# VectorE adds the bias to expert tile 0 ahead of the two normalisations of x, and to tile 1 behind them

## The chip, the cores and the metric

The program runs on one core of a Trainium2 chip. The core has five engines with their own instruction streams, which meet only at semaphores: TensorE (PE in the profile, its weight loads PEld), VectorE (DVE), ScalarE (ACT), GpSimd (POOL) and SyncE (SP), the last of which only starts transfers here. The metric is the device time of one execution in microseconds (us), lower is better.

## The reference

One block of a transformer on x of 8 batches of 2048 tokens, 256 wide, all in float32:

```python
h = layernorm(x) * (1 + ca) + sa
x = x + ga * attention(h)            # one head of 256, rotary q and k, softmax over 2048 keys
h = layernorm(x) * (1 + cb) + sb
x = x + gb * ffn(h)                  # 8 experts, each token goes to the best of them
```

The six gates and shifts come from a small product per batch. In `ffn` a router of two layers scores the 8 experts, the token goes to the one with the highest score (the first of equals), and `ffn(h) = h @ expert_W[e] + expert_b[e]`. A token is multiplied with one expert only.

## The kernel before

A step handles one pair of token tiles (256 tokens) of one batch; there are 8 steps in a batch and 64 in all, and some tail work after them. In a step the kernel overlaps four stages that belong to different tokens:

- A (steps of all batches but the last): for the next batch, normalise x (`moments_a`, `apply_a`), turn it on TensorE (`turn_a`), and project k, q and v from it.
- B: the attention of this pair. It has two query tiles. Per tile there are scores for four banks of 512 keys (`score`, L1434), maxima (`max_bank`, L1000), exponentials on ScalarE (L736), turning of the probabilities (`turn_prob`, L1511), their split into a high and a low part (L744 on ScalarE, `prob_low`, L1011, on VectorE), and the products with v (`weigh`, L1525). The scores of the first tile of the next pair are made ahead, at the end of the step (`score_ahead`).
- C: for the pair before, the second normalisation, the router (`route` on VectorE, ending in L1084, whose result `hot` names the expert of each token), and the place of each token in its expert's list (`rank` on TensorE, L1558 to L1572, and `rank` on VectorE, L1089 to L1101). The rows are then scattered to lists in memory.
- D (from step 6 on, so 58 steps): two full tiles of 128 tokens of one expert each, fetched from these lists. TensorE turns them and multiplies them with the expert's matrix (`expert`, L1595, tile 0 into bank S1, tile 1 into bank S2), VectorE adds the expert's bias (`expert_out(g, u)`, L1151, which writes `y`), GpSimd multiplies with the gate and adds x (`gate_rows`, L566 and L569), and the rows are stored.

Every product of float32 operands is made as three products of high and low parts, which is why TensorE has so many matmuls and why VectorE subtracts a high part so often.

The order on each engine is the order in which `step` is written for it: no scheduler moves anything. A wait stands in front of the instruction that needs it and holds up everything behind it on that engine. On TensorE the place in question is the sequence expert 0, expert 1, `rank`, then `score_ahead(g, 1)` and `score_ahead(g, 2)`, which write new scores into S1 and S2. Each waits until VectorE has read the expert sum out of the bank:

```python
if g.D and 0 < k <= FULL:
    pe.wait_ge(d_y, FULL * g.nD + k)
```

On VectorE the place is between `route` and `rank`. `apply_a` is two tensor_scalar instructions of 128x256 at L938, from `xa` to `xa`; `expert_out` is one tensor_tensor per tile. Steps with both A and D are steps 6 to 55, 50 of them. Seven of these are the last steps of their batches (`g.split`): there VectorE also splits the k and v of the next batch (L989, L995). The 8 steps of the last batch have D but no A, so no `apply_a`.

Of the kernel before, what the change touches and what calls it, by code (L numbers as in the profile page):

```python
# [68 lines left out]
def some(count):  # L69

    return not isinstance(count, int) or count > 0
# [54 lines left out]
def adaln_block(nc, x, wq, wk, wv, wo, w1, b1, w2, b2, expert_W, expert_b, c, wmod, cos_t, sin_t, out):  # L126
    ctx = ExitStack()
    with ctx:
# [755 lines left out]
        def _(dve):  # L884
# [86 lines left out]
            def trig_k(p, odd=0, buffers=1):  # L971
                trig(p, odd, buffers, k_proj, proj_a[odd][0], q_rotated, p, k_trig)

            def trig_q(p, odd=0, buffers=1):
                trig(p, odd, buffers, q_proj, proj_a[odd][1], k_staged, p + 1, q_trig)

            def gate_v(p, iA, bA, odd=0):

                dve.wait_ge(ga_in, 16 * (bA + 1))
                dve.wait_ge(v_proj, p + 1)  # L980
                dve.tensor_tensor(v_stage[:, bass.ds(2 * iA, 2), :],
                                  proj_a[odd][2][:, :].rearrange("p (t d) -> p t d", t=2),
                                  ga_row[:, :].unsqueeze(1).to_broadcast([P, 2, DIM]), ALU.mult).then_inc(v_staged, 1)
# [8 lines left out]
            def split_v(b, k):  # L992
                dve.wait_ge(v_high, KB * b + k + 1)
                ks = slice(KPB * k, KPB * (k + 1))
                dve.tensor_tensor(vl[:, ks, :], v_stage[:, ks, :], vh[:, ks, :].bitcast(F32), ALU.subtract  # L995
                                  ).then_inc(v_split, 1)
# [12 lines left out]
            def prob_low(n, u, k):  # L1009
                dve.wait_ge(p_high, KB * (2 * n + u) + k + 1)  # L1010
                dve.tensor_tensor(ptl[:, k % 2, :], W[k % 2][:, :], pth[:, k % 2, :].bitcast(F32), ALU.subtract  # L1011
                                  ).then_inc(p_low, 1)
# [14 lines left out]
            def moments_c(nC):  # L1027
                dve.wait_ge(x1_done, 2 * (nC + 1))
                ln_moments(x1, statsC, mvC, rstdC, c_stats, c_mean, c_var, nC)

            def apply_c(nC, bC):
                if some(nC):
                    for u in range(2):
                        dve.wait_ge(scattered[u], 16 * nC)
                    dve.wait_ge(c_turned, nC)
                else:
                    dve.wait_ge(s_gated, 32)
                dve.wait_ge(cb_in, 32 * (bC + 1))
                number = row[:, :, ID].bitcast(I32)
                dve.tensor_scalar(number, number, float(PAIR), None, ALU.add)  # L1040
                for u in range(2):
                    last = dve.scalar_tensor_tensor(out=row[:, u, Z], in0=x1[:, u, :], scalar=mvC[:, u, 0:1],
                                                    in1=cb_row[:, :], op0=ALU.subtract, op1=ALU.mult)
                last.then_inc(c_scaled, 1)
                dve.wait_ge(c_rstd, nC + 1)
                dve.wait_ge(c_scaled, nC + 1)
                for u in range(2):
                    last = dve.scalar_tensor_tensor(out=row[:, u, Z], in0=row[:, u, Z], scalar=rstdC[:, u:u + 1],
                                                    in1=sb_row[:, :], op0=ALU.mult, op1=ALU.add)
                last.then_inc(c_z, 1)  # L1050
# [9 lines left out]
            def route(nC):  # L1060

                dve.wait_ge(logits_sum, nC + 1)
                at = ROUTE * nC
                wide = [P, 2, EXPERTS]
                sums = M[:, 0:4 * EXPERTS].rearrange("p (t e) -> p t e", t=2)
                dve.tensor_tensor(logits[:, :, :], sums[:, :, 0:EXPERTS],
                                  b2_row[:, :].unsqueeze(1).to_broadcast(wide), ALU.add).then_inc(routed, 1)
                dve.wait_ge(routed, at + 1)
                dve.tensor_tensor(logits[:, :, :], logits[:, :, :], sums[:, :, EXPERTS:], ALU.add).then_inc(routed, 1)
                dve.wait_ge(routed, at + 2)  # L1070
                dve.tensor_reduce(best[:, :], logits[:, :, :], AX_X, ALU.max).then_inc(routed, 1)
                dve.wait_ge(routed, at + 3)
                dve.tensor_tensor(cand[:, :, :], logits[:, :, :], best[:, :].unsqueeze(2).to_broadcast(wide), ALU.is_ge
                                  ).then_inc(routed, 1)
                dve.wait_ge(routed, at + 4)
                dve.tensor_tensor(wanted[:, :, :], cand[:, :, :], descend[:, :].unsqueeze(1).to_broadcast(wide),
                                  ALU.mult).then_inc(routed, 1)
                dve.wait_ge(routed, at + 5)
                dve.tensor_reduce(first_best[:, :], wanted[:, :, :], AX_X, ALU.max).then_inc(routed, 1)
                if some(nC):  # L1080
                    dve.wait_ge(rank_sum, nC)
                dve.wait_ge(routed, at + 6)
                first = first_best[:, :].unsqueeze(2).to_broadcast(wide)
                dve.tensor_tensor(hot[:, :, :], wanted[:, :, :], first, ALU.is_equal).then_inc(hot_ready, 1)  # L1084
# [63 lines left out]
            def expert_out(g, u):  # L1148
                dve.wait_ge(bias_in[u], 16 * (g.nD + 1))
                dve.wait_ge(d_sum, FULL * g.nD + u + 1)  # L1150
                dve.tensor_tensor(y[:, u, :], summed_d[u][:, 0:DIM], y[:, u, :], ALU.add).then_inc(d_y, 1)  # L1151
# [100 lines left out]
            def step(g):  # L1252

                if g.C:
                    moments_c(g.nC)
                if g.A:
                    trig_k(g.nA)
                if g.B:
                    prob_low(g.n, 0, 0)
                    prob_low(g.n, 0, 1)  # L1260
                if g.C:
                    apply_c(g.nC, g.bC)
                if g.A:
                    trig_q(g.nA)
                    gate_v(g.nA, g.i, g.bA)
                if g.B and g.first:
                    split_v(g.b, 2)
                    split_v(g.b, 3)
                if g.B:
                    prob_low(g.n, 0, 2)  # L1270
                    prob_low(g.n, 0, 3)
                if g.C:
                    low_c(g.nC)
                if g.B:
                    for k in range(KB):
                        max_bank(g.n, 1, k)
                    negate_max(g.n, 1)
                if g.A:
                    moments_a(g.nA + 1)
                if g.B:  # L1280
                    denominator(g.n, 0)
                    residual(g.n, 0)

                if g.B:
                    prob_low(g.n, 1, 0)
                    prob_low(g.n, 1, 1)
                if g.D:
                    for u in range(FULL):
                        low_d(g, u)
                if g.ahead:  # L1290
                    max_bank(g.n + 1, 0, 0)
                if g.split:
                    split_k(g.b + 1, 2)
                if g.B:
                    prob_low(g.n, 1, 2)
                if g.C:
                    route(g.nC)
                if g.A:
                    apply_a(g.nA + 1)
                if g.D:  # L1300
                    expert_out(g, 0)
                    expert_out(g, 1)
                if not g.ahead:
                    levels()
                if g.C:
                    rank(g.nC)
                if g.B:
                    prob_low(g.n, 1, 3)
                if not g.ahead:
                    candidates()  # L1310
                    pick_last(0)
                if g.split:
                    split_k(g.b + 1, 3)
                if g.ahead:
                    for k in range(1, KB):
                        if g.split and k == KB - 1:
                            split_v(g.b + 1, 0)
                        max_bank(g.n + 1, 0, k)
                    negate_max(g.n + 1, 0)
                if g.pick:  # L1320
                    pick(g.nC, g.nP, FULL, g.nA + 1 if g.A else 0)
                if g.B:
                    denominator(g.n, 1)
                if g.split:
                    split_v(g.b + 1, 1)
                if g.B:
                    residual(g.n, 1)
# [486 lines left out]
```

## Time and profile before

| | |
|---|---|
| median of 3 runs | 2364.62 us (2364.5 to 2365.11) |
| profiled execution | 2366.72 us, of which the span is 2365.0 us |
| TensorE busy | 2277.8 us, 96% of the span |
| VectorE busy | 1769.9 us, 75% |
| ScalarE busy | 1018.7 us, 43% |
| GpSimd busy | 977.9 us, 41% |
| granted TensorE clock, mean | 0.988 |
| one step of a middle batch, start to start | 34.98 us |

The busy time counts instructions from start to end, and matmuls overlap, so 96% says that TensorE seldom stands still, not that it does its most. The granted clock is the share of the full TensorE clock that the chip allowed; it reads 1.00 in each of six stretches of 30 to 150 us between 450 and 2130 us. A step's length is the distance between the same instruction in two neighbouring steps (1022.05 and 1057.03 us).

### The profile page before, as it was taken

The numbers are of one execution on the slowest core, as the hardware profiler recorded it, in microseconds if no ns is written. First come the engines' busy times: TensorE is split into PE (matmuls) and PEld (weight loads), VectorE is DVE, ScalarE is ACT, GpSimd is POOL, SyncE is SP. The second block draws the span as 40 slices with busy tenths as digits, with TensorE's granted clock in tenths as the row PEclk, the third lists the DMA queues.
The fourth block names the chain that finished last, engine by engine and source line by source line (L and its number), as shares of the span: only waits on it lengthen the run. The fifth ranks groups of instructions, "written<-read, shape, count | busy, mean of one in ns | idle before, by whom it ended". The sixth has DMA issues, their size and how long they took to land.

```text
span 2365.0 us, 54471 instructions
## 1 busy us (share of the span) xinstructions
PE 2277.8 (96%) x16695; PEld 2108.0 (89%) x16695; DVE 1769.9 (75%) x4824; ACT 1018.7 (43%) x2265; POOL 977.9 (41%) x1112
## 2 busy tenths in 40 slices
PE   7899999999999999999999999999999999999985
PEld 6799999999899999999989999899999999899974
DVE  6866778777877778777787777877777777866665
ACT  2344454434534445444454444444354343544430
POOL 4322344434534435433453444443453443533325
PEclk9999999999999999999999999999999999999987
DMA  6212223323323323323323322322323322322225
GB/s 215 79 59 71 68 83 126 94 81 116 98 89 117 103 74 119 108 79 108 113 73 117 115 82 95 119 90 91 116 85 101 117 85 88 111 93 88 89 94 163
DMA packets 138769, 237.35 MB, mean 100 GB/s; under 512 B 16144, under 2 KB 91536, under 8 KB 138624
## 3 DMA queue, kind: packets, MB, share of 16 engines
q1 hardware_dynamic: 114000, 153.34, 21.6%
q0 software_dynamic: 16560, 67.51, 8.0%
q10 hardware_dynamic: 8064, 14.68, 1.6%
q8 instruction: 76, 1.25, 0.2%
q14 instruction: 69, 0.57, 0.1%
HBM read 148.01 MB, written 87.47 MB: 100 GB/s over the span
## 4 chain that ended last, share of the span: by engine, by line
PE 80%; DVE 12%; issue 3%; ACT 3%; DMA 1%; POOL 0%; DVEq 0%; POOLq 0%; ACTq 0%; SPq 0%
PE S L1434 38%; PE O L1525 26%; PE W L1511 8%; PE M L1442 2%; PE M L1434 2%; ACT pth L744 1%; DVE ptl L1011 1%; PE S L1576 1%; DVE xa L938 1%; DVE kl L989 1%; DVE bank_max L1000 1%; DVE y L1151 1%; DVE turned_x L968 1%; PE M L1549 1%; PE S L1595 1%
## 5 line engine op out<-in xcount | busy, mean ns | idle before, releaser
L1525 PE MATMUL O<-vh,pth 128*128 128x256 f32 x2048 | 586.2, 286 | 9.5 <-DVE ptl L1011 9.5
L1525 PE MATMUL O<-vh,ptl 128*128 128x256 f32 x2048 | 575.6, 281 | 0.0
L1525 PE MATMUL O<-vl,pth 128*128 128x256 f32 x2048 | 574.4, 280 | 0.0
L744 ACT ACTIVATE pth<-W 128x512 fp32r<-128x512 f32 x512 | 293.1, 603 | 540.6 <-PE W L1511 536.6
L1000 DVE TENSOR_REDUCE bank_max<-S 128x1 f32<-128x512 f32 x512 | 341.7, 684 | 141.9 <-PE S L1434 141.8
L1434 PE MATMUL S<-kh,qh 128*128 128x512 f32 x1024 | 428.5, 418 | 16.0 <-DVE y L1151 13.1
L1011 DVE TENSOR_TENSOR ptl<-W,pth 128x512 fp32r<-128x512 f32 x512 | 336.5, 684 | 141.6 <-ACT pth L744 140.4
L1434 PE MATMUL S<-kh,ql 128*128 128x512 f32 x1024 | 406.3, 397 | 0.0
L1434 PE MATMUL S<-kl,qh 128*128 128x512 f32 x1024 | 405.7, 396 | 0.0
L1525 PEld LDWEIGHTS O<-vh,pth 128*128 128x128 f32 x2048 | 386.6, 189 | 19.2 <-DVE ptl L1011 13.1
L736 ACT ACTIVATE prob<-S,neg_max 128x512 f32<-128x512 f32 x512 | 345.2, 687 | 132.9 <-DVE neg_max L1006 132.9
L1525 PEld LDWEIGHTS O<-vl,pth 128*128 128x128 f32 x2048 | 386.7, 189 | 6.4
L1525 PEld LDWEIGHTS O<-vh,ptl 128*128 128x128 f32 x2048 | 385.4, 188 | 0.0
L1511 PE MATMUL W<-ident,prob 128*128 128x128 f32 x2048 | 290.2, 274 | 3.1 <-ACT prob L736 3.1
L1434 PEld LDWEIGHTS S<-kh,qh 128*128 128x128 f32 x1024 | 193.3, 189 | 56.6 <-issue 12.5
L1511 PEld LDWEIGHTS W<-ident,prob 128*128 128x128 f32 x2048 | 231.0, 141 | 3.5 <-issue 3.5
L1434 PEld LDWEIGHTS S<-kh,ql 128*128 128x128 f32 x1024 | 192.9, 188 | 46.0
L532 POOL TENSOR_TENSOR ql<-q_in,qh 128x512 fp32r<-128x512 f32 x65 | 84.9, 1306 | 343.9 <-ACT qh L713 341.2
L1434 PEld LDWEIGHTS S<-kl,qh 128*128 128x128 f32 x1024 | 194.4, 190 | 35.2
L566 POOL TENSOR_TENSOR y<-y,taken_rows 128x256 f32<-128x256 f32 x116 | 83.1, 738 | 301.7 <-DVE y L1151 301.7
L683 ACT ACTIVATE hmod<-M,colA 128x256 f32<-128x256 f32 x122 | 62.3, 561 | 275.1 <-PE M L1442 275.1
L968 DVE TENSOR_TENSOR turned_x<-S,cs 128x512 f32<-128x512 f32 x240 | 154.1, 683 | 15.2 <-PE S L1434 11.3
(290 smaller groups left out, 4599.8 us busy)
## 6 DMA issues: line engine op xcount, KB each, us to landing
taken_rows<-expert_rows SPq DMA_DIRECT2D x116, 386.0 KB, 3.4
q_in<-q_rotated SPq DMA_DIRECT2D x64, 256.0 KB
x<-in_x SPq DMA_DIRECT2D x64, 256.0 KB, 3.2
xa<-in_x SPq DMA_DIRECT2D x61, 256.0 KB
y<-in_expert_b SPq DMA_DIRECT2D x116, 128.0 KB, 3.5
q_rotated<-q_rot ACTq DMA_DIRECT2D x56, 256.0 KB, 2.5
cs<-cos_table SPq DMA_DIRECT2D x61, 128.0 KB, 2.5
cs<-sin_table SPq DMA_DIRECT2D x61, 128.0 KB, 2.9
```

The source lines that it names most:

```text
L532: pool.tensor_tensor(low, whole, high.bitcast(F32), ALU.subtract).then_inc(low_sem, 1)
L566: pool.tensor_tensor(y[:, u, :], y[:, u, :], taken_rows[:, u, G], ALU.mult).then_inc(d_gated, 1)
L683: last = act.activation(dst[:, ch, :], src(ch), ACT.Identity, bias=col[:, 2 + ch:3 + ch], scale=col[:, ch:ch + 1])
L736: act.activation(prob[:, k * BANK:(k + 1) * BANK], S[k][:, :], ACT.Exp, bias=neg_max[:, u:u + 1], accum_out=bank_sum[:, u, k:k + 1]).then_ ...
L744: act.activation(pth[:, k % 2, :], W[k % 2][:, :], ACT.Copy).then_inc(p_high, 1)
L968: last = dve.tensor_tensor(r[:, :, :], half, table, ALU.mult)
L1000: dve.tensor_reduce(bank_max[:, u, k:k + 1], S[k][:, :], AX_X, ALU.max).then_inc(maxed, 1)
L1011: dve.tensor_tensor(ptl[:, k % 2, :], W[k % 2][:, :], pth[:, k % 2, :].bitcast(F32), ALU.subtract).then_inc(p_low, 1)
L1434: last = pe.matmul(out_, l_, r_, start=k == 0, stop=k == n - 1)
L1442: last = pe.transpose(bank_[:, ch * PAIR + u * P:ch * PAIR + (u + 1) * P], src[:, u, ch * P:(ch + 1) * P], ident[:, :])
L1511: last = pe.transpose(W[k % 2][:, j * P:(j + 1) * P], prob[:, at:at + P], ident[:, :])
L1525: last = pe.matmul(O[:, 0:DIM], l_[:, k % 2, js], r_[:, t, :], start=(k == 0 and j == 0 and l_ is pth and r_ is vh), stop=(k == KB - 1 and ...
```

## The change

In VectorE's step the call for tile 0 moves up over `apply_a`. Nothing else is edited; the instructions are the same ones, and so are their waits.

```diff
                 if g.C:
                     route(g.nC)
+                if g.D:
+                    expert_out(g, 0)
                 if g.A:
                     apply_a(g.nA + 1)
                 if g.D:
-                    expert_out(g, 0)
                     expert_out(g, 1)
                 if not g.ahead:
                     levels()
```

VectorE's instructions in a step with A and D, around the router's end (`hot`), the normalisation (`xa`), the bias (`y`, from banks S1 and S2) and the first of the ranking (`cand`):

```order
 L1079 TENSOR_REDUCE first_best<-wanted 128x2 [waits route_step]
 L1084 TENSOR_TENSOR hot<-wanted,first_best 128x16 [waits route_step,rank_sum]
-L938 TENSOR_SCALAR xa<-xa,mvA,rstdA 128x256 [waits a_rstd]
-L938 TENSOR_SCALAR xa<-xa,mvA,rstdA 128x256
 L1151 TENSOR_TENSOR y<-S1,y 128x256 [waits d_sum,bias_in0]
+L938 TENSOR_SCALAR xa<-xa,mvA,rstdA 128x256 [waits a_rstd]
+L938 TENSOR_SCALAR xa<-xa,mvA,rstdA 128x256
 L1151 TENSOR_TENSOR y<-S2,y 128x256 [waits d_sum,bias_in1]
 L1089 TENSOR_TENSOR cand<-M,hot 128x16 [waits rank_sum]
```

One instruction changed its place with two; this is so in each of the 50 steps with A and D, and the steps of the last batch read as before, since nothing stands between `hot` and `y` there.

TensorE's instructions behind the ranking in the same steps, with the two waits for `y` (`d_y`); before and now they are the same, up to a line number that is one higher:

```order
L1572 MATMUL M<-seen,eights 128x8
L1488 REGISTER_ALU [waits d_y]
L1434 MATMUL S1<-kh,qh 128x512 [waits exped]
L1434 MATMUL S1<-kl,qh 128x512
L1434 MATMUL S1<-kh,ql 128x512
L1434 MATMUL S1<-kh,qh 128x512
L1434 MATMUL S1<-kl,qh 128x512
L1434 MATMUL S1<-kh,ql 128x512
L1488 REGISTER_ALU [waits d_y]
L1434 MATMUL S2<-kh,qh 128x512 [waits exped]
L1434 MATMUL S2<-kl,qh 128x512
```

Nothing moved here; the first wait is for tile 0, the second, six matmuls later, for tile 1.

## Rows read from the trace of the kernel before

**Rows 1.** The page: the chain that ended last, its shares by engine
```profile
PE 80%; DVE 12%; issue 3%; ACT 3%; DMA 1%; POOL 0%; DVEq 0%; POOLq 0%; ACTq 0%; SPq 0%
```
**Rows 2.** Waits of PE: us in total, times, longest
```profile
PE S L1434 <- DVE y L1151: 13.1, 50, 0.5
PE O L1525 <- DVE ptl L1011: 9.5, 9, 2.6
...
PE M L1558 <- DVE hot L1084: 3.3, 7, 0.5
```
**Rows 3.** Timeline of DVE, a middle step: start, duration, instruction, idle before
```profile
1022.15 0.73 DVE L938 TENSOR_SCALAR xa<-xa,mvA,rstdA 128x256 f32<-128x256 f32 x2
1022.79 0.74 DVE L1151 TENSOR_TENSOR y<-S,y 128x256 f32<-128x256 f32 x2
...
1023.54 0.51 DVE L1091 TENSOR_TENSOR hot<-hot 128x8 bf16<-128x8 bf16 x1
```
**Rows 4.** Timeline of PE, the same step, behind the ranking
```profile
1022.98 0.17 PE L1572 MATMUL M<-seen,eights 128*128 128x8 bf16 x1
1023.34 0.49 PE L1434 MATMUL S<-kh,qh 128*128 128x512 f32 x1 [0.19 <-DVE y L1151]
...
1024.85 0.39 PE L1434 MATMUL S<-kh,qh 128*128 128x512 f32 x1
```
**Rows 5.** Timeline of PE, a step of the last batch
```profile
2107.02 0.17 PE L1572 MATMUL M<-seen,eights 128*128 128x8 bf16 x1
2107.05 0.47 PE L1434 MATMUL S<-kh,qh 128*128 128x512 f32 x1
```
**Rows 6.** Timeline of DVE, the same step of the last batch
```profile
2106.31 0.42 DVE L1151 TENSOR_TENSOR y<-S,y 128x256 f32<-128x256 f32 x1
2106.97 0.42 DVE L1151 TENSOR_TENSOR y<-S,y 128x256 f32<-128x256 f32 x1 [0.24 <-PE S L1595]
...
2107.40 0.23 DVE L1091 TENSOR_TENSOR hot<-hot 128x8 bf16<-128x8 bf16 x1
```
**Rows 7.** Timelines of DVE and POOL, setting up the first batch
```profile
39.77 1.14 DVE L938 TENSOR_SCALAR y<-y,mvA,rstdA 128x256 f32<-128x256 f32 x2
...
39.99 0.76 POOL L547 TENSOR_TENSOR q_rot<-turned_x 128x256 f32<-128x256 f32 x1 [0.52 <-DVE turned_x L968]
```
**Rows 8.** Timeline of POOL, the middle step
```profile
1023.29 1.43 POOL L566 TENSOR_TENSOR y<-y,taken_rows 128x256 f32<-128x256 f32 x2 [5.49 <-DVE y L1151]
1024.68 1.43 POOL L569 TENSOR_TENSOR y<-y,taken_rows 128x256 f32<-128x256 f32 x2
...
1028.71 1.29 POOL L532 TENSOR_TENSOR hxl<-hmod,hxh 128x512 fp32r<-128x512 f32 x1
```
**Rows 9.** Timeline of DVE, the middle step's end and the next one's start
```profile
1028.29 0.69 DVE L1000 TENSOR_REDUCE bank_max<-S 128x1 f32<-128x512 f32 x1 [1.15 <-PE S L1434]
...
1029.71 0.34 DVE L1124 TENSOR_TENSOR turned_x<-pending,top 128x32 f32<-128x32 f32 x1
...
1033.53 1.29 DVE L968 TENSOR_TENSOR turned_x<-S,cs 128x512 f32<-128x512 f32 x2 [0.27 <-PE S L1434]
1034.74 1.27 DVE L1011 TENSOR_TENSOR ptl<-W,pth 128x512 fp32r<-128x512 f32 x2
```
**Rows 10.** Timeline of PE, the first product with v behind them
```profile
1036.09 0.28 PE L1525 MATMUL O<-vh,pth 128*128 128x256 f32 x1
```
**Rows 11.** Timeline of PE, a batch's last step and the next one
```profile
1199.14 0.50 PE L1434 MATMUL S<-kh,qh 128*128 128x512 f32 x1 [0.50 <-DVE y L1151]
...
1213.08 0.39 PE L1525 MATMUL O<-vh,pth 128*128 128x256 f32 x1 [0.87 <-DVE ptl L1011]
```
**Rows 12.** Timeline of DVE over the same two steps
```profile
1193.11 0.76 DVE L1144 TENSOR_TENSOR hdl<-S,hdh 128x256 fp32r<-128x256 f32 x2 [1.30 <-ACT hdh L689]
...
1205.94 1.10 DVE L1124 TENSOR_TENSOR turned_x<-pending,top 128x32 f32<-128x32 f32 x1
...
1226.77 0.48 DVE L1024 SCALAR_TENSOR_TENSOR x<-O,inv_sum,x 128x256 f32<-128x256 f32 x1 [0.29 <-PE O L1525]
```

## The prediction

> **What bounds the kernel now.** I read the chain of waits first, since it says which engine the end follows: TensorE holds 80% of it, VectorE 12% [rows 1]. So time comes back only where TensorE stands still. The waits of TensorE say where that is: the longest in total is for `y` of L1151, 13.1 us in 50 waits [rows 2], and 50 is the number of steps with both A and D, so each such step has one. The timelines of one middle step then show how it comes about. VectorE does `apply_a` first, two instructions in 0.73 us from 1022.15, then both bias additions from 1022.79, 0.74 us for two and so 0.42 for one, the second 0.32 or 0.33 behind the first [rows 3]. TensorE's ranking issues its last matmul at 1022.98, and the scores into bank S1 start at 1023.34 with 0.19 us of idle put down to `y` [rows 4]. `y` of tile 0 ended at 1022.79 + 0.42 = 1023.21, and TensorE woke 0.13 us behind that.
>
> The idle time is not all of the loss. Matmuls overlap: in the last batch, where nothing waits here, the scores start 0.03 us behind the start of the ranking's last matmul [rows 5]; here 1023.34 - 1022.98 = 0.36. The loss is 0.33 us for an idle time of 0.19, 0.14 more per wait.
>
> **The change part by part.** Nothing is added or removed: two instructions of 0.73 us together go behind one of 0.42. Times below count from the start of the ranking's last matmul.
>
> *The wait for tile 0.* The last batch runs VectorE in the new order already, with `y` right behind the router. There the first `y` starts at 2106.31 - 2107.02 = -0.71 [rows 5, 6]; it would end at -0.29 and TensorE could know it at -0.16. The scores need it at 0.03. So the whole loss of the wait goes, with 0.2 us to spare. Over the 50 steps: 13.1 + 50 x 0.14 = 20.1 us.
>
> *What does not come through: the last step of a batch.* Seven of the 50 waits are in steps where the next batch's k and v are split; there the idle time is 0.50 us [rows 11], seven other waits for `hot` stand ahead of it [rows 2], and TensorE is held up again at 1213.08, 0.87 us, for `ptl` [rows 11]. On VectorE I find no wait for another engine between 1193.11 and 1226.77 [rows 12]: in that stretch it is the bound, and a TensorE that arrives earlier at 1213.08 only waits longer. So 7 x (0.50 + 0.14) = 4.5 us stays where it is, and 20.1 - 4.5 = 15.6 us is left, from 43 steps (0.36 each).
>
> *What the moved normalisation costs.* In the old order GpSimd stands idle during `apply_a`: its first product waits for `y` and starts 0.50 us behind it, 1023.29 - 1022.79 [rows 3, 8]. In the new order that product of 0.73 us starts at -0.71 + 0.50 = -0.21, while `apply_a` starts at -0.71 + 0.33 = -0.38. The set-up of the first batch has the same meeting: GpSimd starts a tensor_tensor 0.22 us into the two instructions of L938, and they take 1.14 us and not 0.73 [rows 7]. I take these 0.41 us; the bounds are 0 (no hold) and 0.73 (a whole GpSimd instruction, half of 1.43, rows 8). `apply_a` then ends at 0.76, `y` of tile 1 runs from 0.67 to 1.09 and is known at 1.22. The scores into S2 start 1024.85 - 1023.34 = 1.51 behind those into S1 [rows 4], at 1.54. So 0.3 us covers it; without this cover, or beyond it, each 0.1 us would cost 43 x 0.1 = 4.3 us.
>
> The Trainium skill, SBUF — State Buffer, section Who interferes with whom, speaks against the change: a VectorE tensor_scalar in a two-port mode and a GpSimd instruction take one port pair as a lock, and the later of the two is blocked for the whole of the other. Rows 7 agree that the pair is held up; but a full block and then a full run would end `apply_a` 0.17 us later than they show. By it the sum would be about 1 us smaller, as an estimate, through the split steps alone.
>
> *What else VectorE does late.* `rank` starts some 0.4 us later, but its first small bfloat16 instruction gets back about 0.3: 0.51 us with GpSimd's products beside it, 0.23 in the last batch, where it falls between them [rows 3, 6]. Behind that `max_bank` waits 1.15 us for TensorE [rows 9], so in a middle step the delay is gone by then. In the seven split steps VectorE has no such pause, and what it loses there is real: between 0 and 0.41 us each, and I take 0.1, since the long L1124 there (1.10 us at 1205.94 against 0.34 in a middle step, rows 9 and 12) seems to stand until GpSimd is done and would swallow most of a small delay. 7 x 0.1 = 0.7 us.
>
> *What GpSimd does late.* Its second product must now wait for `y` of tile 1: 0.67 + 0.50 = 1.17, and with three instructions of 0.72 it ends at 3.3. Before, it ended its second pair at 1024.68 + 1.43 - 1022.98 = 3.13. So the scatters and the subtraction of 1028.71 behind it come 0.2 us later, while TensorE is 0.33 earlier: 0.53 later as TensorE sees it. L1124 of VectorE ends with that subtraction, at 1030.05 against 1030.00 [rows 8, 9], so VectorE's tail of the step slips by as much. Two covers take it: the 0.27 us for which L968 waits for TensorE [rows 9], and from the end of the first `ptl`, 1034.74 + 0.68, to its product at 1036.09 [rows 9, 10], 0.67 us. Together 0.9 against 0.53. This is what is late next, with some 0.3 us to spare.
>
> The sum: -15.6 + 0.7 = -14.9 us. The profiled execution took 2366.72 us, so it would take 2351.8; the median shown is 2.1 us (0.09%) below that execution, and so the forecast for the median is 2364.62 - 14.9 = 2349.7 us.
>
> **The rivals.**
>
> *The split steps keep their share.* If the end of such a step follows TensorE after all, all 20.1 us come: 2344.5. For it: VectorE's chain of 33 us is read from a few rows, and TensorE's wait of 0.87 is shorter than the stretch. Against it: TensorE already waits three times there.
>
> *Half of the gain is taken back at the next wait.* GpSimd or VectorE slips by 0.2 us more than I have, and `ptl` of the next step is late for TensorE. At 0.18 us per step, 43 x 0.18 = 7.7 us go: 2357.4. For it: the cover left is 0.3 us and was 0.9. Against it: each piece of the slip has a row.
>
> *No change.* `y` of tile 0 can't start at once because its expert sum isn't ready, or something else holds TensorE at the same place: 2364.6. Against it: rows 5 and 6 show this order at work.
>
> *Slower: TensorE waits for tile 1.* The place is the second wait for `d_y`. Its price begins when `y` of tile 1 is known past 1.54, and the kernel is slower than before once that is past 1.54 + 0.33 = 1.87, so when `apply_a` takes 0.65 us more than the 1.14 of rows 7: 1.8 us. Two whole GpSimd instructions in its way, 0.73 + 1.43 = 2.16, would do it: known at 2.24, 0.37 us lost per step beyond the gain, 43 x 0.37 = 16 us, 2380.6. For it: the 0.83 us of cover has never been tried. Against it: GpSimd has one instruction to run until `y` of tile 1 is there.
>
> **How the numbers follow.** A measurement of this kernel can tell about 0.2%, 4.7 us, from no change. My forecast has 0.70 and by itself 2347 to 2353, from the bounds of the split steps and of the wait. All 20 us: 0.10. Half taken back: 0.10, of which 0.03 ends within 0.2%. No change: 0.05. Slower: 0.05. So faster 0.70 + 0.10 + 0.07 = 0.87, same 0.08, slower 0.05. The range takes in the case of all 20 us at its lower end and half taken back at its upper: 2344 to 2358.
>
> **What would show it.** The waits of TensorE for `y` of L1151 should be gone from the middle steps, and the scores should start 0.03 us behind the ranking; L938 should take about 1.1 us for two, and a middle step 34.98 - 0.36 = 34.6 us. TensorE's wait for `ptl` in the step behind a split step should grow from 0.87 to about 1.5 us. I am wrong if waits for `y` stay (then for tile 1), or if a new wait for `ptl` appears in the middle steps.

## The result and the profile after

The median fell from 2364.56 us to **2348.14 us** (4 runs, 2347.9 to 2350.89); the ratio is 0.9932 with an interval of [0.992, 0.9944]. The profiled execution took 2350.89 us, its span 2348.0. From the `hot` of step 6 to that of step 56, the 50 steps with A and D, the timelines give 1760.89 us before and 1744.37 after: 16.5 us less. So the whole difference lies in these steps.

Line numbers of the changed kernel are one higher from L1303 on: the scores are L1435, the last matmul of the ranking L1573, the products with v L1526. First the chain that ended last, its shares by engine (TensorE held 80% of it before), and then TensorE's waits (us in total, times, longest):

```profile
PE 87%; DVE 8%; issue 2%; ACT 2%; DMA 1%; POOL 0%; DVEq 0%; POOLq 0%; ACTq 0%; SPq 0%
```

```profile
PE O L1526 <- DVE ptl L1011: 9.2, 9, 2.6
...
PE S L1435 <- DVE kl L989: 4.4, 8, 0.6
...
PE M L1559 <- DVE hot L1084: 3.4, 7, 0.5
```

The 13.1 us for `y` at the head of [rows 2] are gone, from all 50 steps. A wait that was not in that list has come: 4.4 us for `kl`.

The middle step, VectorE's timeline (start, duration, instruction, idle before), which answers to [rows 3, 9]:

```profile
1015.88 0.17 DVE L1084 TENSOR_TENSOR hot<-wanted,first_best 128x16 bf16<-128x16 f32 x1
1016.06 0.42 DVE L1151 TENSOR_TENSOR y<-S,y 128x256 f32<-128x256 f32 x1
1016.40 1.15 DVE L938 TENSOR_SCALAR xa<-xa,mvA,rstdA 128x256 f32<-128x256 f32 x2
1017.47 0.41 DVE L1151 TENSOR_TENSOR y<-S,y 128x256 f32<-128x256 f32 x1
...
1017.88 0.15 DVE L1091 TENSOR_TENSOR hot<-hot 128x8 bf16<-128x8 bf16 x1
...
1021.71 0.69 DVE L1000 TENSOR_REDUCE bank_max<-S 128x1 f32<-128x512 f32 x1 [1.13 <-PE S L1435]
...
1023.13 0.83 DVE L1124 TENSOR_TENSOR turned_x<-pending,top 128x32 f32<-128x32 f32 x1
...
1027.29 1.29 DVE L968 TENSOR_TENSOR turned_x<-S,cs 128x512 f32<-128x512 f32 x2
1028.50 1.28 DVE L1011 TENSOR_TENSOR ptl<-W,pth 128x512 fp32r<-128x512 f32 x2
```

TensorE in the same step, answering to [rows 4, 10]:

```profile
1016.76 0.17 PE L1573 MATMUL M<-seen,eights 128*128 128x8 bf16 x1
1016.79 0.47 PE L1435 MATMUL S<-kh,qh 128*128 128x512 f32 x1
...
1018.27 0.40 PE L1435 MATMUL S<-kh,qh 128*128 128x512 f32 x1
...
1029.51 0.28 PE L1526 MATMUL O<-vh,pth 128*128 128x256 f32 x1
```

And GpSimd, answering to [rows 8]:

```profile
1016.56 0.84 POOL L566 TENSOR_TENSOR y<-y,taken_rows 128x256 f32<-128x256 f32 x1 [4.95 <-DVE y L1151]
1017.96 0.73 POOL L566 TENSOR_TENSOR y<-y,taken_rows 128x256 f32<-128x256 f32 x1 [0.56 <-DVE y L1151]
1018.65 1.43 POOL L569 TENSOR_TENSOR y<-y,taken_rows 128x256 f32<-128x256 f32 x2
...
1022.60 1.30 POOL L532 TENSOR_TENSOR hxl<-hmod,hxh 128x512 fp32r<-128x512 f32 x1
```

The scores start 0.03 us behind the ranking (1016.79 - 1016.76) and wait for nothing; before it was 0.36 [rows 4]. `apply_a` takes 1.15 us instead of 0.73, since GpSimd's first product starts 0.16 us into it. L1091 has shrunk from 0.51 to 0.15. L1124 has grown from 0.34 to 0.83: it ends at 1023.96, with GpSimd's subtraction (1023.90). The first `ptl` ends at 1028.50 + 0.68 = 1029.18, 0.33 us ahead of its product; before it was 0.67 [rows 9, 10]. VectorE's busy time rose from 1769.9 to 1790.6 us (20.9 more for L938, 20.0 more for L1124, 19.2 less for L1091), and the kernel is faster.

The split step of the same batch, TensorE, answering to [rows 11]:

```profile
1194.45 0.50 PE L1435 MATMUL S<-kh,qh 128*128 128x512 f32 x1 [0.60 <-DVE kl L989]
...
1204.98 0.39 PE L1526 MATMUL O<-vh,pth 128*128 128x256 f32 x1 [0.83 <-DVE ptl L1011]
```

and VectorE there, answering to [rows 12]:

```profile
1184.95 0.76 DVE L1144 TENSOR_TENSOR hdl<-S,hdh 128x256 fp32r<-128x256 f32 x2 [1.29 <-ACT hdh L689]
...
1193.18 1.21 DVE L989 TENSOR_TENSOR kl<-k_stage,kh 128x1024 fp32r<-128x1024 f32 x1
...
1218.66 0.48 DVE L1024 SCALAR_TENSOR_TENSOR x<-O,inv_sum,x 128x256 f32<-128x256 f32 x1 [0.27 <-PE O L1526]
```

The first scores of the next batch need the `kl` that ends at 1193.18 + 1.21 = 1194.39; TensorE is there 0.60 us early. VectorE's stretch without a wait took 33.66 us before (1226.77 - 1193.11) and takes 33.71 now.

Where in a step the time is, seen from TensorE: the mean start of five landmarks behind the first score matmul, over the middle steps of each timeline (35 before, 36 in the others), in us. The last column is the step. The last four kernels are experiments of the next section.

| kernel | scores into S3, behind the turn of `xa` | first product with v | `row` is turned | next ranking | next first score |
|---|---|---|---|---|---|
| before | 3.26 | 12.75 | 16.45 | 34.28 | 34.98 |
| after | 3.24 | 12.72 | 16.41 | 34.24 | 34.59 |
| product gated late | 3.24 | 12.74 | 16.51 | 34.37 | 34.71 |
| both tiles ahead | 3.34 | 12.82 | 16.58 | 34.43 | 34.78 |
| one maximum ahead of tile 1 | 3.34 | 12.86 | 16.60 | 34.45 | 34.79 |
| one maximum behind tile 1 | 3.24 | 12.75 | 16.48 | 34.33 | 34.68 |

Of the 0.39 us by which a step is shorter, 0.35 come at the wait itself (34.98 - 34.28 = 0.70 against 34.59 - 34.24 = 0.35) and 0.04 along the step: half of that at the score matmul that was woken (0.33 us to the next start before, 0.31 now), the rest in small parts up to the next ranking.

### The profile page after: what moved, and what is told of

Read it like the earlier page. It is cut to its first block, busy times and chain, and to the rows that moved or that the text cites. A ratio compares the mean times of both kernels' runs of the same rounds, so it can differ in the third digit from the quotient of the medians.

```text
span 2348.0 us, 54471 instructions
## 1 busy us (share of the span) xinstructions
PE 2267.3 (97%) x16695; PEld 2101.3 (89%) x16695; DVE 1790.6 (76%) x4824; ACT 1018.3 (43%) x2265; POOL 983.2 (42%) x1112
## 4 chain that ended last, share of the span: by engine, by line
PE 87%; DVE 8%; issue 2%; ACT 2%; DMA 1%; POOL 0%; DVEq 0%; POOLq 0%; ACTq 0%; SPq 0%
PE S L1435 38%; PE O L1526 29%; PE W L1512 9%; PE S L1596 3%; PE M L1443 2%; PE M L1435 2%; DVE kl L989 1%; PE S L1577 1%; DVE bank_max L1000 1%; DVE ptl L1011 1%; DVE turned_x L968 1%; PE M L1550 1%; DVE vl L995 0%; DVE turned_x L1124 0%; PE M L1549 0%
## 5 line engine op out<-in xcount | busy, mean ns | idle before, releaser
L1526 PE MATMUL O<-vh,pth 128*128 128x256 f32 x2048 | 586.4, 286 | 9.2 <-DVE ptl L1011 9.2
L1526 PE MATMUL O<-vh,ptl 128*128 128x256 f32 x2048 | 575.5, 281 | 0.0
L1526 PE MATMUL O<-vl,pth 128*128 128x256 f32 x2048 | 574.4, 280 | 0.0
L1435 PE MATMUL S<-kh,qh 128*128 128x512 f32 x1024 | 427.5, 417 | 7.3 <-DVE kl L989 4.4
L1435 PE MATMUL S<-kh,ql 128*128 128x512 f32 x1024 | 406.1, 397 | 0.0
L1435 PE MATMUL S<-kl,qh 128*128 128x512 f32 x1024 | 405.2, 396 | 0.0
L1526 PEld LDWEIGHTS O<-vh,pth 128*128 128x128 f32 x2048 | 386.7, 189 | 18.9 <-DVE ptl L1011 12.9
L1526 PEld LDWEIGHTS O<-vl,pth 128*128 128x128 f32 x2048 | 386.7, 189 | 6.4
L1526 PEld LDWEIGHTS O<-vh,ptl 128*128 128x128 f32 x2048 | 385.3, 188 | 0.0
L1435 PEld LDWEIGHTS S<-kh,qh 128*128 128x128 f32 x1024 | 193.1, 189 | 45.8 <-DVE kl L989 6.9
L1435 PEld LDWEIGHTS S<-kh,ql 128*128 128x128 f32 x1024 | 192.8, 188 | 45.6
L1435 PEld LDWEIGHTS S<-kl,qh 128*128 128x128 f32 x1024 | 194.3, 190 | 34.5
L566 POOL TENSOR_TENSOR y<-y,taken_rows 128x256 f32<-128x256 f32 x116 | 88.6, 766 | 302.6 <-DVE y L1151 302.6
L968 DVE TENSOR_TENSOR turned_x<-S,cs 128x512 f32<-128x512 f32 x240 | 154.2, 684 | 9.7 <-issue 3.3
```

The source lines that it names most:

```text
L566: pool.tensor_tensor(y[:, u, :], y[:, u, :], taken_rows[:, u, G], ALU.mult).then_inc(d_gated, 1)
L968: last = dve.tensor_tensor(r[:, :, :], half, table, ALU.mult)
L1435: last = pe.matmul(out_, l_, r_, start=k == 0, stop=k == n - 1)
L1526: last = pe.matmul(O[:, 0:DIM], l_[:, k % 2, js], r_[:, t, :], start=(k == 0 and j == 0 and l_ is pth and r_ is vh), stop=(k == KB - 1 and ...
```

## Experiments

Line numbers in their rows are shifted by up to four; the tiles' names tell which instruction it is. Each kernel was timed four times or more beside the kernel before on the same chip, which took 2365.05 to 2365.67 us in the median there; so what is said against "the change alone", which ran on one of these chips, is good to some 0.6 us.

### The changed kernel again

> The changed kernel once more, on the chip of the next runs, as what they are compared with. Both theories: 2348 us, 16 us under the kernel before. A step of a middle batch is 34.58 us.

Measured: 2348.44 us (2347.26 to 2350.58), ratio 0.9927 [0.9914, 0.9941]. This is "the change alone" with which the others are compared.

### Which steps give the gain

The old order in the split steps alone, and the new order in the split steps alone:

```diff
-                if g.D:
+                if g.D and not g.split:
                     expert_out(g, 0)
                 if g.A:
                     apply_a(g.nA + 1)
+                    if g.split:
+                        expert_out(g, 0)
```

> New order in the 43 middle steps, old order in the seven last steps of a batch. My theory: in those seven VectorE is the bound, so the order gains nothing there and costs 0.08 us each through the held-up normalisation: 0 to 0.6 us faster than the changed kernel, 2347.5 to 2348.2; TensorE waits 0.50 us for y of tile 0 there again and no longer 0.60 us for kl. Rival: the seven steps bring their share, 7 x 0.64 = 4.5 us; then this kernel is 4.5 us slower than the changed one, 2352.7.

> New order in the seven last steps of a batch only, old order in the 43 middle steps. My theory: no gain, 0 to 0.6 us slower than the kernel before: 2364.5 to 2365.2. Rival (the seven steps bring their share): 4.5 us faster, 2360.

With the old order in the split steps: 2348.83 us (2347.18 to 2349.83), 0.9926 [0.9912, 0.9939]. With the new order only there: 2366.77 us, 1.0005 [0.9996, 1.0014]. The first is 0.4 us above the change alone, where 0 to 0.6 below it was expected, the second 1.1 us above the kernel before, where 0 to 0.6 was: differences that these runs can't tell apart. TensorE's waits, of the first kernel and then of the second:

```profile
PE S L1437 <- DVE y L1151: 3.5, 7, 0.5
...
PE S L1437 <- DVE kl L989: 0.2, 1, 0.2
```

```profile
PE S L1437 <- DVE y L1151: 9.3, 43, 0.5
PE S L1437 <- DVE kl L989: 4.3, 8, 0.6
```

The two waits of a split step are one: where `y` holds TensorE for 3.5 us, `kl` holds it for 0.2, and where `y` does not, `kl` does for 4.3. The 43 middle steps bring everything, the seven split steps nothing. That TensorE is simply held up by VectorE there is what the prediction said; that all 20 us come is refuted.

### What stretches the normalisation, and what it costs

First, GpSimd's product of tile 0 also waits for `y` of tile 1, so that it can't meet `apply_a`:

```diff
-                    pool.wait_ge(d_y, FULL * g.nD + u + 1)
+                    pool.wait_ge(d_y, FULL * (g.nD + 1))
```

> The changed kernel, but GpSimd's first product with the gate waits for y of tile 1 too, so that GpSimd stands still while VectorE normalises x. My theory: GpSimd's product is what stretches the two normalisations, so they take 0.73 us for two instead of 1.15 and y of tile 1 starts 0.41 us earlier; TensorE had 0.3 us to spare there already, so the middle steps stay at 34.58 us and the time at 2347 to 2349. Rival (the two normalisations are longer because they now follow a read of a score bank, whatever GpSimd does): they stay at 1.15 us.

Second, both bias additions ahead of `apply_a`:

```diff
                 if g.D:
                     expert_out(g, 0)
+                    expert_out(g, 1)
                 if g.A:
                     apply_a(g.nA + 1)
-                if g.D:
-                    expert_out(g, 1)
```

> Both bias additions ahead of the two normalisations. My theory: only the place of tile 0 matters, since tile 1 had 0.3 us to spare already; the normalisations still meet GpSimd's products and end at 1.5 us behind the start of the ranking's last matmul, where TensorE's turn needs them at 2.8: the middle steps stay at 34.58 us, the time is 2347 to 2349.5. Rival (part of the gain is still held up by tile 1, or the turn waits): a middle step is over 0.1 us shorter, or longer, 4 us or more either way.

The late gate: 2355.29 us (2351.64 to 2356.56), 0.995 [0.9936, 0.9963], 7 us slower than the change alone, where I expected no loss. A middle step of it on VectorE, GpSimd and TensorE:

```profile
1018.44 0.73 DVE L938 TENSOR_SCALAR xa<-xa,mvA,rstdA 128x256 f32<-128x256 f32 x2
...
1025.20 1.07 DVE L1124 TENSOR_TENSOR turned_x<-pending,top 128x32 f32<-128x32 f32 x1
...
1030.81 1.28 DVE L1011 TENSOR_TENSOR ptl<-W,pth 128x512 fp32r<-128x512 f32 x2
```

```profile
1019.57 1.44 POOL L566 TENSOR_TENSOR y<-y,taken_rows 128x256 f32<-128x256 f32 x2 [5.92 <-DVE y L1151]
...
1024.92 1.30 POOL L532 TENSOR_TENSOR hxl<-hmod,hxh 128x512 fp32r<-128x512 f32 x1
```

```profile
1031.47 0.28 PE L1435 MATMUL S<-wvh,hxl 128*128 128x256 f32 x1
1031.59 0.34 PE L1526 MATMUL O<-vh,pth 128*128 128x256 f32 x1
1031.77 0.28 PE L1526 MATMUL O<-vl,pth 128*128 128x256 f32 x1
```

The hardware part was right: without GpSimd's product beside it, `apply_a` takes 0.73 us again, so that product is what stretched it to 1.15. The price was not. Both products now run one after the other, so GpSimd's tail is later: its subtraction ends 8.31 us behind `hot` (1026.22 - 1017.91) and not 8.02 (1023.90 - 1015.88). L1124 ends with it, VectorE's chain to `ptl` is later by as much, and the first product starts 0.10 us behind the end of its `ptl` (1031.59 - 1030.81 - 0.68). The second one follows it by 0.18 us instead of 0.12, and so 0.28 behind `ptl`. In no middle step of any of these kernels does the second product start less than 0.27 us behind the end of `ptl`, also where the first starts only 0.05 behind it. So a step loses as soon as its first product starts less than some 0.16 us (0.28 - 0.12) behind `ptl`. No wait stands in the row; the loss shows only in the distances, and in the table as 16.51 against 16.41. It is 0.08 of the 0.12 us by which a middle step is longer. Behind the split steps a wait that can be seen has come, TensorE's for GpSimd's subtraction, 3.1 us in 6.

Both tiles ahead: 2361.29 us (2359.33 to 2363.88), 0.9984 [0.9975, 0.9993]; most of the gain is gone, and my expectation was wrong a second time; the rival, that the turn waits, held. VectorE, and then GpSimd:

```profile
1021.58 0.42 DVE L1151 TENSOR_TENSOR y<-S,y 128x256 f32<-128x256 f32 x1 [0.27 <-PE S L1595]
1021.92 1.15 DVE L938 TENSOR_SCALAR xa<-xa,mvA,rstdA 128x256 f32<-128x256 f32 x2
```

```profile
1025.42 1.06 POOL L589 DMA_INDIRECT expert_rows<-row,slot  x1 [1.06 <-DVE seen L1101]
...
1027.77 1.29 POOL L532 TENSOR_TENSOR hxl<-hmod,hxh 128x512 fp32r<-128x512 f32 x1
```

VectorE stands 0.27 us for the sum of tile 1, `apply_a` is stretched all the same, and everything behind it is late: the turn of `xa` (the 3.34 of the table), the ranking, and GpSimd's scatter, which waits for the ranking's `seen`. The subtraction ends 8.36 us behind `hot`. In the split steps it is worse: TensorE's wait for `kl` is 7.3 us in total, up to 1.0, and such a step is some 0.8 us longer, a middle step 0.19. So `apply_a` between the two additions fills a gap that VectorE has there anyway.

### How much later tile 1 may be

One useless maximum over 128x256 (it is never read) between `apply_a` and the addition for tile 1 in the 43 middle steps, and then three of them. They write to a tile `fill` of 128x4 that is new in these kernels:

```diff
                 if g.D:
+                    if g.A and not g.split:
+                        for k in range(1):
+                            dve.tensor_reduce(fill[:, k:k + 1], wkl[:, 0, :].bitcast(F32), AX_X, ALU.max)
                     expert_out(g, 1)
```

> The changed kernel with one useless tensor_reduce of 128x256 (about 0.41 us, 0.33 from start to start) between the normalisations and the bias of tile 1, in the 43 middle steps. My theory: the cover of 0.3 us ahead of the second scores, and a like one ahead of the first product with v of the next step, take nearly all of it: 0 to 0.1 us per step, 2348 to 2352. Rival (there is no cover, VectorE is the bound by now): 0.33 us per step, 14 us, 2362.

> As before with three such instructions, 1.0 us. My theory: y of tile 1 is known 0.7 us too late for the scores into S2, and each of the 43 middle steps is 0.6 to 0.75 us longer: 26 to 32 us more than the changed kernel, 2374 to 2380, slower than the kernel before; TensorE waits for y of L1151 ahead of S2. Rival (no cover): 1.0 us per step, 43 us, 2391.

One: 2356.62 us (2356.31 to 2357.96), 0.9965 [0.9951, 0.9978], 8.2 us above the change alone, between the two expectations. Three: 2385.72 us (2384.1 to 2387.71), 1.0087 [1.0074, 1.0101], 37 us above it, more than the 26 to 32 expected. TensorE's scores around S2 with one maximum, and its wait for `y` with three:

```profile
1018.81 0.40 PE L1439 MATMUL S<-kh,ql 128*128 128x512 f32 x1
1019.08 0.49 PE L1439 MATMUL S<-kh,qh 128*128 128x512 f32 x1
1019.41 0.40 PE L1439 MATMUL S<-kl,qh 128*128 128x512 f32 x1
```

```profile
PE S L1439 <- DVE y L1152: 21.5, 43, 0.7
```

The starts with one are 0.27 and 0.33 us apart; in a series that nothing holds up they are 0.23 or 0.24. So TensorE did wait for tile 1, about 0.04 us, and the woken matmul cost some 0.09 more: in the mean of the middle steps the 0.10 by which S3, next in the table, has moved (3.34). No row has an idle time, since the matmul before is shown as lasting 0.40 us, longer than the distance to the next. With three, 0.50 us of idle per step are shown and 37.3 / 43 = 0.87 are lost, 0.75 of them at S2 by the starts. This is the place of the prediction's slower rival, reached by other means.

A middle step with one maximum is 0.21 us longer than in the changed kernel. Behind the 0.10 at S2, some 0.05 come at the first product with v, and 0.05 in the twelve matmuls of the expert, which take 1.39 us from the first start to the last, against 1.34. That last part is not VectorE's delay: all four kernels with a maximum have it, wherever it stands, and also in the last batch, where no maximum runs. It comes with the tile `fill` or the code for it (which, and why, is not shown), and over 58 steps it is 58 x 0.05 = 2.9 us.

To tell whether GpSimd's late second product makes the loss at `ptl` or VectorE's own delay, the same maximum was put directly behind the addition, ahead of `rank`:

```diff
                     expert_out(g, 1)
+                if g.D and g.A and not g.split:
+                    for k in range(1):
+                        dve.tensor_reduce(fill[:, k:k + 1], wkl[:, 0, :].bitcast(F32), AX_X, ALU.max)
```

> The kernel after, and in the 43 middle steps one useless maximum over 128x256 on VectorE (result never read) directly behind the bias addition for tile 1, ahead of rank. With the same instruction ahead of that addition the time was 8.2 us above the kernel after. Theory: that price was paid by GpSimd, whose second product waits for y of tile 1 and whose products and additions then ended later against VectorE's pick. Here y of tile 1 and GpSimd come when they do in the kernel after, and VectorE's own 0.3 us are swallowed by the wait of max_bank for TensorE (some 1.1 us): 0 to 2 us more than the kernel after, 2348 to 2350.5, the middle step within 0.05 us of 34.58. Rival: VectorE's own delay is what cost 8 us, wherever in the step it stands (rank and what follows it come later): 2355 to 2357, and the middle step 34.75 or more.

Measured: 2353.41 us (2351.28 to 2354.51), 0.9951 [0.9938, 0.9965], 5 us above the change alone: between the theory and the rival, and in the range of neither. GpSimd's scatter shows a part of why:

```profile
1018.52 1.06 POOL L590 DMA_INDIRECT expert_rows<-row,slot  x1 [0.37 <-issue]
```

It starts 4.57 us behind `hot` (1013.95), against 4.37 in the changed kernel (1020.25 - 1015.88), though GpSimd's additions end 4.20 us behind it in both. It is `rank` that holds it up: the scatter starts 0.97 us behind the end of `seen` here (1017.55), in the kernel with both tiles ahead (1024.45) and in the next part's first (1025.24); in the changed kernel `seen` had ended 1.47 us earlier. So VectorE's delay is not swallowed by the wait of `max_bank`; it reaches VectorE again by way of GpSimd. The subtraction ends 8.21 us behind `hot`, and the step is 34.68 us in the mean, 0.09 longer, and 34.65 in most. But only 0.04 of these 0.09 lie at the first product with v; the other 0.05 are those of the expert's matmuls. Without them some 2 us are left of the 5, the upper end of what the theory gave: a delay of VectorE behind tile 1 costs little here.

### GpSimd's additions moved behind its subtraction

If the subtraction beside L1124 is what is late, it can be made early: the two additions of L569 go behind the scatters and the subtraction. They become a function of their own, `add_rows`. Alone, with the one maximum ahead of tile 1, and with the edit of the next part:

```diff
                 if g.A:
                     low_a(g.nA + 1)
                 if g.D:
+                    add_rows(g)
                     for u in range(FULL):
                         store_rows(g, u)
```

> The changed kernel, with GpSimd's two additions of x (L569) moved behind its scatters and its subtraction (L532), right ahead of the stores. My theory: the subtraction then ends where ScalarE lets it, some 1 us earlier for VectorE's L1124, which shrinks from 0.83 us to 0.5 or less; the first product with v of the next step has more to spare, but TensorE did not wait there, so a middle step stays at 34.58 us and the time at 2346 to 2350. Rival (that place already holds TensorE up in the changed kernel): a middle step is 0.05 us or more shorter, 2346 or less.

> The same, with the one useless tensor_reduce ahead of the bias of tile 1 in the middle steps, which made the changed kernel 8 us slower. My theory: those 8 us were lost at the first product with v of the next step, by way of GpSimd's queue and L1124, and not at the scores into S2; with the additions moved the place has 0.5 us or more to spare, and the instruction costs 0 to 3 us: 2348 to 2351. Rival (they were lost at the scores into S2, which wait for y of tile 1): the 8 us stay, 2356.

> Both edits that may help: the subtraction of the next batch's k moved to GpSimd in the last steps of a batch, and GpSimd's additions behind its subtraction. My theory: in the middle steps nothing changes; in the last steps of a batch L1124 no longer stands 1.1 us for GpSimd, so VectorE, the bound there, gains up to 0.9 us seven times more: 2336 to 2343. Rival (the two edits crowd GpSimd): 2343 or more, no better than the first alone.

All three were slower than the kernel before: 2374.80 us (1.0041 [1.0028, 1.0055]), 2406.96 (1.0176 [1.0163, 1.019]) and 2374.76 (1.0042 [1.0029, 1.0056]). My theory failed in each, by 24 us and more, and so did the rivals of the first two; in the third the rival that it brings nothing held. VectorE and TensorE in a middle step of the first, then GpSimd:

```profile
1029.62 0.35 DVE L1127 TENSOR_TENSOR turned_x<-pending,top 128x32 f32<-128x32 f32 x1
1029.90 0.76 DVE L1129 TENSOR_SCALAR chosen_now<-pending,top 128x16 f32<-128x16 f32 x1
1030.69 0.67 DVE L1132 TENSOR_TENSOR turned_x<-turned_x,taken 128x32 f32<-128x32 f32 x1
```

```profile
1035.89 0.28 PE L1438 MATMUL S<-wvh,hxl 128*128 128x256 f32 x1
1036.25 0.39 PE L1529 MATMUL O<-vh,pth 128*128 128x256 f32 x1
```

```profile
1028.63 1.29 POOL L532 TENSOR_TENSOR hxl<-hmod,hxh 128x512 fp32r<-128x512 f32 x1
1029.89 1.42 POOL L571 TENSOR_TENSOR y<-y,taken_rows 128x256 f32<-128x256 f32 x2
```

The subtraction does end earlier (7.59 us behind `hot`) and the first instruction of the pick takes 0.35 us again. But the additions follow at once, and now the pick's next two instructions stand beside them: 0.76 and 0.67 us, in the changed kernel 0.22 and 0.19. VectorE's residual starts 10.04 us behind `hot` (1032.37 - 1022.33) and not 9.47 (1025.35 - 1015.88). The first product comes 0.36 us behind the matmul before it, where 0.12 is the usual distance, again with no idle time in its row. With the maximum in front it is worse still: the first instruction of the pick meets both,

```profile
1043.04 1.86 DVE L1128 TENSOR_TENSOR turned_x<-pending,top 128x32 f32<-128x32 f32 x1
```

and TensorE's waits for `ptl` grow to 41.2 us in 53. So what follows the late subtraction mattered as much as when it ends: in the changed kernel GpSimd issues transfers at that point, which leave VectorE alone. The third kernel loses the gain of the next part as well. Its middle steps lose 0.43 us, nearly all of it at the first product with v, like those of the first (0.40). Behind a split step the first product now waits 1.85 us for `ptl`, where the next part's kernel has some 0.88, and in four of six such places the granted clock then reads 0.50, the lower of its two levels (1.2 GHz), for about 3 us; one such product, and the stretch behind it (us, busy time of PE, PEld, DVE, ACT and POOL, granted clock, DMA share, GB/s):

```profile
646.38 0.39 PE L1528 MATMUL O<-vh,pth 128*128 128x256 f32 x1 [1.85 <-DVE ptl L1015]
```

```profile
647.50:650.30 2.80, 2.80 (x15) 2.80 (x15) 2.70 (x7) 0.60 (x1) 0.00 (x0) 0.50 0.66 182
```

In that stretch the products are 0.21 us apart and not 0.12, and from a split step's scores into S1 to those of the step behind it passes 38.9 us there, 37.3 where the clock stayed at its upper level, and 36.4 in the next part's kernel.

### The split steps made lighter

If VectorE is the bound in the split steps, work taken from it there must show. One more of the four pieces of `kl` (L989) goes to GpSimd, which has idle times of over 3 us in that step; ScalarE makes its high part earlier, and the waits that count these pieces are changed to match:

```diff
                 if g.split:          # GpSimd
                     split_k(g.b + 1, 0)
...
+                if g.split:
+                    split_k(g.b + 1, 1)
                 if g.C:
                     low_part(hidl[:, :], hid[:, :], hidh[:, :], hid_high, hid_low, g.nC + 1)
                 if g.split:
-                    split_k(g.b + 1, 1)
+                    split_k(g.b + 1, 2)
...
-                if g.split:          # VectorE
-                    split_k(g.b + 1, 2)
```

> The changed kernel with one subtraction for the third bank of the next batch's k moved from VectorE to GpSimd, and its copy on ScalarE moved up, in the last step of a batch. My theory: VectorE is the bound there, so what it is spared (0.9 us of 1.72, as it then waits for the turned probabilities) is gained seven times: 4 to 8 us faster than the changed kernel, 2340 to 2344. Rival (GpSimd, 2.4 us busy for it, is as late as VectorE, or its subtraction holds up the router's small instructions): no gain, 2348 or more.

Measured: **2342.70 us** (2341.86 to 2344.57), 0.9903 [0.9888, 0.9918], 5.7 us below the change alone, as expected, and the fastest of all. GpSimd's new piece, and TensorE's waits:

```profile
1181.94 2.38 POOL L532 TENSOR_TENSOR kl<-k_stage,kh 128x1024 fp32r<-128x1024 f32 x1
```

```profile
PE S L1434 <- DVE kl L990: 2.7, 8, 0.4
```

The seven waits for `hot` are gone, which by the starts is 0.64 us in each of these steps, and those for `kl` are down from 4.4 to 2.7 us. This is the other half of the test on the split steps: an earlier TensorE brought nothing there, an earlier VectorE does.

## Why the prediction came out as it did

The forecast was 2349.7 us, the result 2348.1.

*What bounds the kernel.* TensorE, as read: its wait went, VectorE became busier by 20.7 us, and the time fell.

*The wait for tile 0.* `y` starts at 1016.06 - 1016.76 = -0.70 (said: -0.71), and the scores 0.03 behind the ranking, as in the last batch [rows 5, 6]. The term itself was a little small: 0.36 us per step were forecast and 0.39 lost. At the wait it was 0.35, idle time and overlap together; the 0.04 behind it, half of it the restart of the woken matmul, I had not counted. Over 43 steps that makes 1.3 us, most of the difference between forecast and result.

*The split steps.* That they bring nothing was right, and the two kernels with one kind of step each show it. The step that failed is where TensorE would stand instead: "a TensorE that arrives earlier at 1213.08 only waits longer", with the wait for `ptl` growing from 0.87 to about 1.5 us. It went to 0.83. TensorE stops 10.5 us earlier, at the first scores of the next batch, for the `kl` of L989. I had looked only at the waits that stood in the list before, and this one was hidden there behind the wait for `y`. The price was the same because both places hang on one chain of VectorE. What VectorE loses there was put at 0.1 us per step; with the old order in these steps the 50 steps are 0.7 us shorter (1743.70 against 1744.43), which is 0.1 for each of seven; with the new order only in these steps they are 0.8 us longer than before (1761.67 against 1760.89), which says the same.

*The moved normalisation.* `apply_a` takes 1.15 us (said: 1.14), the addition for tile 1 ends 1.12 us behind the ranking's last matmul (1.09), and S2 is written at 1.51 (1.54). The late gate shows that GpSimd's product is what holds it. The Trainium skill, SBUF — State Buffer, section Who interferes with whom, has the later of the two blocked for the whole of the other. The trace agrees with the hold, and it ends with GpSimd: the pair ends at 1017.55 and the product at 1017.40. But the 0.15 us between them are less than a whole run of one of the two instructions, whose pair takes 0.73 alone, and [rows 7] have 0.16 (40.91 and 40.75). So what was left behind GpSimd's end was a part of a run: the block is not contradicted, but the sum that put a full run behind it was the worse one.

*The covers behind it.* The `max_bank` wait is 1.13 us, as before, and an earlier one of 0.44 is used up; L968 no longer waits; the first product has 0.33 us left where "some 0.3" were forecast. But that is not all to spare. A step loses once that room falls below some 0.16 us (the late gate), so 0.17 is usable, and the narrowest middle step of the changed kernel had 0.18. I had counted such a distance for `y`, 0.13, and not for `ptl`.

*The rivals.* All 20 us: refuted by the two kernels with one kind of step each. Half taken back at `ptl`: it did not happen, but its mechanism is real and near. The subtraction's end behind `hot`, the room of the first product behind its `ptl`, and the step go together in these kernels:

| kernel | subtraction ends | first product behind `ptl` | middle step |
|---|---|---|---|
| after | 8.02 us | 0.33 us | 34.59 us |
| one maximum behind tile 1 | 8.21 | 0.20 | 34.68 |
| product gated late | 8.31 | 0.10 | 34.71 |
| one maximum ahead of tile 1 | 8.34 | 0.20 | 34.79 |
| both tiles ahead | 8.36 | 0.13 | 34.78 |

(The second and third columns are of one step, the fourth is the mean. In the mean the third reads 0.36, 0.17, 0.12, 0.19 and 0.14. The last two also lose 0.1 at S2 or at the turn of `xa`, and the two with a maximum 0.05 in the expert's matmuls.) Slower through tile 1: it did not happen either. With three maxima, some 0.33 us apart, tile 1 would be known at 1.12 + 0.13 + 0.98 = 2.23 us behind the ranking, almost the 2.24 of that rival, and the time was 2385.7 us where the rival gave 2380.6. The mechanism holds, its price was too small. In the trace S2 is written 2.16 us behind the ranking in the mean, which by the rival's sum is 0.29 us lost per step beyond the gain; a middle step lost 0.44 (35.42 against 34.98), the restart at S2 being 0.10 of it and the expert's matmuls 0.05. The 0.83 us of cover that the rival names is 0.65 by its own sum (1.87 - 1.22).

## What to carry to other kernels

When a wait of the bounding engine is taken away, list what that engine needs next and when each is ready, also the operands for which it does not wait now: the next wait is often hidden behind the present one. A step whose other engine runs without a pause gains nothing from it; there, take work from that engine. An instruction that is moved to fill a gap costs little as long as it is in the gap; look at what GpSimd does beside the instructions that are late, and not only at when it ends.

## What was not expected of the hardware

- A wait of TensorE can cost time with no idle time in any row. Matmuls are shown longer than the distance between their starts (0.40 against 0.23 us for a score, 0.28 against 0.12 for a product with v), so a delay below the difference is invisible in the list of waits, and the woken matmul then takes about 0.1 us longer to the next (0.33 for 0.24; up to 0.23 for 0.12). Some 3 of the 7 us of the late gate and some 5 of the 8 us of the one maximum ahead of tile 1 went this way. Distances between starts show it.
- A VectorE instruction with two small inputs (L1124, 128x32) was held until GpSimd's work beside it ended: 0.34, 0.83, 1.07 and 1.86 us in four kernels, where L1129 of the same shape takes 0.19 undisturbed. In the last it was held over GpSimd's subtraction and both additions behind it, not let in between, in 33 of 38 steps (630 to 2000 us); with the additions last and no maximum it was let in between in 38 of 39 steps. What decides is not shown.
- A tensor_scalar pair of 0.73 us came out 0.42 longer beside a GpSimd product of 0.84, and two instructions of the pick 0.54 and 0.48 longer beside two additions of 1.42 us together. In the changed kernel the second of these two stands beside GpSimd's issue of an indirect transfer instead, and takes 0.19 us.
